# Multiplying the second attention layer's sums by W2 in the second update instead of its rows

### What is the reference?

```python
def gat_layer(h, W, a_src, a_dst, src, dst, concat):
    n = h.shape[0]
    nh, nf = a_src.shape
    hp = (h @ W.T).reshape(n, nh, nf)
    e = (hp[src] * a_src).sum(-1) + (hp[dst] * a_dst).sum(-1)
    e = jnp.where(e > 0, e, NEG_SLOPE * e)
    e_max = jax.ops.segment_max(e, dst, num_segments=n)
    ex = jnp.exp(e - e_max[dst])
    e_sum = jax.ops.segment_sum(ex, dst, num_segments=n)
    alpha = ex / (e_sum[dst] + 1e-16)
    out = jax.ops.segment_sum(hp[src] * alpha[..., None], dst, num_segments=n)
    return out.reshape(n, nh * nf) if concat else out.mean(axis=1)
...
h = jax.nn.relu(gat_layer(x, W1, a1_src, a1_dst, src, dst, True))
return gat_layer(h, W2, a2_src, a2_dst, src, dst, False)
```

### What was edited?

The feature stage no longer multiplies by W2: it multiplies each tile by the two score columns only, and stores the rows after ReLU, which ScalarE applies in one instruction per turn from SBUF to SBUF. The second update transposes each tile of gathered sums, multiplies it by W2, and VectorE adds the product times the reciprocal. The normalisation there moves to ScalarE, and x + xn goes to a tile of its own. The rows stored for the last layers are 257 wide instead of 513; the last layers gather x + xn from the output.

```diff
-SW = 2 * D + 1
+SW = D + 1
...
-        wh = sb(c, nc, "f_wh", [P, KC, EW2])
+        wh = sb(c, nc, "f_wh", [P, KC, 2])
...
-        php = [ps(c, nc, f"f_php{n}", [P, 512]) for n in range(4)]
+        php = [ps(c, nc, f"f_php{n}", [P, 512]) for n in range(2)]
...
-            for out, in_ in ((wh[:, :, 0:D], T["W2_t"].rearrange("(c p) n -> p c n", p=P)),
-                             (wn[:, :, :], T["W2"].rearrange("(c p) n -> p c n", p=P)),
+            for out, in_ in ((wn[:, :, :], T["W2"].rearrange("(c p) n -> p c n", p=P)),
                              (aa[:, :, :], T["a2"].rearrange("(c p) n -> p c n", p=P))):
                 sp.dma_start(out, in_).then_inc(S["par"], 16)
 
             def load(t):
                 after(sp, S["pt"], (t - NS + 1) * EU)
+                after(sp, S["relu"], t - NS + 1)
                 sp.dma_start(s_t[:, t % NS], from_edge[:, t * EU:t * EU + EU, :]).then_inc(ins[t % NS], 16)
 
...
             for t in range(turns):
                 if t + NS < turns:
                     load(t + NS)
-                sp.wait_ge(S["hp"], t * EU + EU)
+                sp.wait_ge(S["relu"], t + 1)
+                sp.wait_ge(S["hp"], t + 1)
                 sp.dma_start(to_edge[:, t * EU:t * EU + EU, :], hp_t[:, t % NS]).then_inc(outs[t % NS], 16)
...
                 pe.wait_ge(S["tr"], i + 1)
-                after(pe, S["hp"], i - 3)
+                t, j = i // EU, i % EU
+                if j == 0:
+                    after(pe, S["hp"], t - 1)
                 for k in range(KC):
-                    o = pe.matmul(php[i % 4][:, 0:EW2], tr_t[:, i % 2, k, :], wh[:, k, :], start=(k == 0), stop=(k == KC - 1))
+                    o = pe.matmul(php[t % 2][:, 2 * j:2 * j + 2], tr_t[:, i % 2, k, :], wh[:, k, :], start=(k == 0), stop=(k == KC - 1))
                 o.then_inc(S["mm"], 1)
 
         @block.scalar
         def _(act):
             for i in range(ET):
+                t = i // EU
+                if i % EU == 2:
+                    after(act, outs[t % NS], 16 * (t // NS))
+                    act.activation(hp_t[:, t % NS, :, 0:D], s_t[:, t % NS, :, 0:D], ACT.Relu).then_inc(S["relu"], 1)
...
-                for i in range(t * EU, t * EU + EU):
-                    v.wait_ge(S["mm"], i + 1)
-                    v.tensor_copy(hp_t[:, t % NS, i % EU, :], php[i % 4][:, 0:EW2]).then_inc(S["hp"], 1)
-                v.wait_ge(S["hp"], t * EU + EU)
+                v.wait_ge(S["mm"], t * EU + EU)
+                v.tensor_copy(hp_t[:, t % NS, :, D:EW2], php[t % 2][:, 0:2 * EU].rearrange("p (i h) -> p i h", h=2)).then_inc(S["hp"], 1)
+                v.wait_ge(S["hp"], t + 1)
...
 def second_update(nc, T, C):
-    NB = 4
+    NB, NR = 5, 4
...
         @block.sync
         def _(sp):
             sp.dma_start(wr[:, :], T["ffn_wr"].rearrange("d o -> (d o)").partition_broadcast(P)).then_inc(S["par"], 16)
             sp.dma_start(br[:, :], T["ffn_br"].partition_broadcast(P)).then_inc(S["par"], 16)
...
+            sp.dma_start(wh[:, :, :], T["W2_t"].rearrange("(c p) n -> p c n", p=P)).then_inc(S["par"], 16)
+
+            def load(g):
+                after(sp, S["row"], g - NB + 1)
+                sp.dma_start(x_t[:, g % NB], rows(T["x2"], g)).then_inc(ins[g % NB], 16)
+
+            for g in range(NB):
+                load(g)
+            for g in range(G):
                 sp.wait_ge(S["row"], g + 1)
...
+                sp.dma_start(rows(T["sel"], g), row_t[:, g % NR]).then_inc(outs[g % NR], 16)
+                sp.dma_start(rows(T["out"], g), out_t[:, g % NR]).then_inc(outs[g % NR], 16)
+                if g + NB < G:
+                    load(g + NB)
+            for b in range(NR):
+                sp.wait_ge(outs[b], 32 * len(range(b, G, NR)))
 
         @block.gpsimd
         def _(pool):
             for g in range(G):
...
+                after(pool, S["var"], g - NB + 1)
                 for j in range(J):
...
+                    pool.indirect_dma_start(ag_t[:, g % NB, j, :], None, T["sums2"],
+                                            bass.IndirectOffsetOnAxis(ap=C["last_i"][:, g * J + j:g * J + j + 1], axis=0))\
+                        .then_inc(got[g % NB], 16)
+
+        @block.tensor
+        def _(pe):
+            pe.wait_ge(S["par"], 48)
+
+            def turn(i):
+                g, j = i // J, i % J
+                if j == 0:
+                    pe.wait_ge(got[g % NB], 16 * J * (g // NB) + 16 * J)
+                after(pe, S["tr"], i - 1)
+                for k in range(KC):
+                    o = pe.transpose(pt[i % 2][:, k, :], ag_t[:, g % NB, j, k * P:(k + 1) * P], C["ident"][:, :])
+                o.then_inc(S["pt"], 1)
+
+            turn(0)
+            for i in range(G * J):
+                if i + 1 < G * J:
+                    turn(i + 1)
+                g, j = i // J, i % J
+                pe.wait_ge(S["tr"], i + 1)
+                if j == 0:
+                    after(pe, S["sum"], g - 1)
+                for k in range(KC):
+                    o = pe.matmul(po[g % 2][:, j, :], tr_t[:, i % 2, k, :], wh[:, k, :], start=(k == 0), stop=(k == KC - 1))
+                o.then_inc(S["mm"], 1)
 
         @block.scalar
         def _(act):
...
+            def turned(g):
+                for i in range(g * J, g * J + J):
+                    act.wait_ge(S["pt"], i + 1)
+                    after(act, S["mm"], i - 1)
+                    act.copy(tr_t[:, i % 2], pt[i % 2][:, :, :]).then_inc(S["tr"], 1)
+
+            def root(g):
+                act.wait_ge(S["var"], g + 1)
+                act.activation(sd[:, g % 3], ve[:, g % 3], ACT.Sqrt).then_inc(S["std"], 1)
+
+            def norm(g):
+                act.wait_ge(S["rs"], g + 1)
+                after(act, outs[g % NR], 32 * (g // NR))
+                for j in range(J):
+                    i = act.activation(row_t[:, g % NR, j, 0:D], x_t[:, g % NB, j, :], ACT.Identity, bias=nb[:, g % 2, j:j + 1],
+                                       scale=rs[:, g % 2, j:j + 1])
+                i.then_inc(S["xn"], 1)
+
+            turned(0)
+            turned(1)
+            root(0)
+            for g in range(G):
+                if g + 2 < G:
+                    turned(g + 2)
+                if g + 1 < G:
+                    root(g + 1)
+                norm(g)
 
         @block.vector
         def _(v):
...
+            step = Steps(v, S["step"])
+            v.wait_ge(S["par"], 48)
+
+            def variance(g):
+                x, ag = x_t[:, g % NB], ag_t[:, g % NB]
+                v.wait_ge(ins[g % NB], 16 * (g // NB) + 16)
+                v.wait_ge(got[g % NB], 16 * J * (g // NB) + 16 * J)
+                step.then(v.tensor_scalar(rz[:, :], ag[:, :, D], 1e-16, None, ALU.add))
                 step.then(v.reciprocal(rz[:, :], rz[:, :]))
+                v.wait_ge(S["mm"], g * J + J)
                 for j in range(J):
...
+                    i = v.scalar_tensor_tensor(x[:, j, :], po[g % 2][:, j, :], rz[:, j:j + 1], x[:, j, :], ALU.mult, ALU.add)
+                i.then_inc(S["sum"], 1)
+                v.wait_ge(S["sum"], g + 1)
+                for j in range(J):
+                    i = v.bn_stats(stats[:, j, :], x[:, j, :])
                 step.then(i)
...
+                for j in range(J):
+                    i = v.bn_aggr(mv[:, g % 3, j, :], stats[:, j, :])
+                step.then(i)
+                v.tensor_scalar(ve[:, g % 3], mv[:, g % 3, :, 1], LN_EPS, None, ALU.add).then_inc(S["var"], 1)
+
+            def scales(g):
                 v.wait_ge(S["std"], g + 1)
...
+                after(v, S["xn"], g - 1)
+                step.then(v.reciprocal(rs[:, g % 2], sd[:, g % 3]))
+                v.scalar_tensor_tensor(nb[:, g % 2], mv[:, g % 3, :, 0], -1.0, rs[:, g % 2], ALU.mult, ALU.mult).then_inc(S["rs"], 1)
+
+            def write(g):
+                x, row = x_t[:, g % NB], row_t[:, g % NR]
+                v.wait_ge(S["xn"], g + 1)
+                after(v, S["row"], g)
                 for j in range(J):
                     i = v.scalar_tensor_tensor(junk[:, j, :], row[:, j, 0:D], 1.0, wr[:, :], ALU.mult, ALU.mult,
                                                accum_out=wt[:, j:j + 1])
                 step.then(i)
                 step.then(v.tensor_scalar(wt[:, :], wt[:, :], br[:, 0:1], None, ALU.add))
                 v.tensor_copy(cols(C["wsel"], g), wt[:, :])
...
+                v.tensor_copy(row[:, :, D], wt[:, :])
+                v.tensor_tensor(out_t[:, g % NR], x, row[:, :, 0:D], ALU.add).then_inc(S["row"], 1)
+
+            variance(0)
+            for g in range(G):
+                scales(g)
+                if g + 1 < G:
+                    variance(g + 1)
+                write(g)
...
                     a = n * J + j
                     pool.indirect_dma_start(xe[:, n % NX, j, :], None, T["sel"],
                                             bass.IndirectOffsetOnAxis(ap=C["row_i"][:, 0, a:a + 1], axis=0)).then_inc(x_in[n % NX], 16)
```

(71 more changed lines are left out.)

### What did one profiled run look like?

One profiled execution on the slowest core, in us unless ns is written; L12 is line 12 of the kernel. 1 busy time (PEld: TensorE's weight loads), 2 busy tenths in 40 slices (PEclk: granted clock), 3 DMA queues, 4 the chain that ended last, 5 costly groups with the idle time before them and its releaser, 6 DMA issues. The chain is left out here.

```text
span 4777.6 us, 51441 instructions
## 1 busy us (share of the span) xinstructions
PE 3426.2 (72%) x14805; PEld 2537.6 (53%) x14805; DVE 2903.3 (61%) x8282; ACT 1559.5 (33%) x3628; POOL 1958.8 (41%) x1953
## 2 busy tenths in 40 slices
PE   6867656657988999687759985977662000699998
PEld 5655535544665666444437774866551000656666
DVE  7889948861133122499958996758776998800001
ACT  2268833331122122377743331323332000022221
POOL 0066647777750000377747630027542442022221
PEclk9977768878999999899979997989996555599999
DMA  7889868743135122488957754768885887021110
GB/s 245 289 301 321 295 177 271 245 158 110 36 90 157 36 63 63 141 284 278 274 183 235 230 169 166 245 215 301 294 279 206 283 282 234 10 74 59 59 53 29
DMA packets 302140, 888.49 MB, mean 186 GB/s; under 512 B 64870, under 2 KB 113355, under 8 KB 296737
## 3 DMA queue, kind: packets, MB, share of 16 engines
q1 hardware_dynamic: 203200, 637.69, 38.9%
q0 software_dynamic: 93184, 221.17, 16.5%
q10 hardware_dynamic: 5472, 26.15, 1.3%
HBM read 452.11 MB, written 442.68 MB: 187 GB/s over the span
## 5 line engine op out<-in xcount | busy, mean ns | idle before, releaser
L1693 PE MATMUL m_py<-m_w,m_ht 128*112 128x256 f32 x1856 | 405.4, 379 | 0.0
L1677 PE MATMUL m_ph<-m_xt,m_w 128*128 128x448 f32 x928 | 367.4, 555 | 36.4 <-ACT m_xt L1726 28.1
L979 POOL DMA_INDIRECT e_msg<-t_z,k_lane_i x235 | 245.2, 1043 | 335.3 <-POOLq L92 227.0
L1848 POOL DMA_INDIRECT d_yg<-t_y,k_from x160 | 168.5, 1053 | 502.8 <-POOLq L92 454.1
L1693 PEld LDWEIGHTS m_py<-m_w,m_ht 128*112 128x112 f32 x1856 | 326.1, 177 | 69.9
L2509 DVE TENSOR_TENSOR n_yt<-n_py,n_b 128x1024 f32<-128x1024 f32 x20 | 24.5, 1225 | 530.5 <-PE n_py L2474 530.5
L1731 ACT ACTIVATE m_ht<-m_ph,m_b 128x448 f32<-128x448 f32 x224 | 133.2, 635 | 642.4 <-PE m_ph L1677 418.7
L1750 DVE TENSOR_SCALAR m_ht<-m_ph,m_b 128x448 f32<-128x448 f32 x224 | 145.5, 680 | 296.6 <-PE m_ph L1677 294.8
L2296 PE MATMUL s_pc<-s_cnt,k_ones 128*128 128x7 f32 (+1 forms) x26 | 7.7, 368 | 437.1 <-DVE s_cnt L2318 400.8
L1100 POOL DMA_INDIRECT e_msg<-t_hp,k_src_pos x235 | 243.3, 1035 | 136.3 <-DVE e_run L1222 71.3
L1743 DVE TENSOR_TENSOR m_yt<-m_py,m_b 112x1024 f32<-112x1024 f32 x56 | 68.3, 1220 | 376.7 <-PE m_py L1693 375.5
(11 more groups left out here) (405 smaller groups left out, 8965.2 us busy)
## 6 DMA issues: line engine op xcount, KB each, us to landing
t_sums<-e_run SPq DMA_DIRECT2D x94, 660.0 KB, 3.9
t_sel<-g_row SPq DMA_DIRECT2D x40, 1026.0 KB
f_s<-t_sums SPq DMA_DIRECT2D x47, 660.0 KB
t_hp<-f_hp SPq DMA_DIRECT2D x47, 645.0 KB, 3.3
t_sums<-e_run SPq DMA_DIRECT2D x47, 645.0 KB, 5.6
t_slots<-h_blank ACTq DMA_DIRECT2D x38, 672.0 KB
m_xe<-t_slots SPq DMA_DIRECT2D x56, 448.0 KB, 5.0
t_y<-m_yt SPq DMA_DIRECT2D x56, 448.0 KB
```

Of the source, the lines that this page charges most:

```text
L979: pool.indirect_dma_start(msg[:, i % NM, :], None, table, bass.IndirectOffsetOnAxis(ap=C["lane_i"][:, i, 0:1], axis=0)).then_inc(g_in[i % ...
L1677: i = pe.matmul(ph[f % 2][:, 0:NW], w1[:, k, c_, f * P:(f + 1) * P], xt[:, c_, :], start=(c_ == 0), stop=(c_ == KC - 1))
L1693: i = pe.matmul(py[b][0:R, j, :], ht[:, b, f, j * R:(j + 1) * R], w2[:, k, f, :], start=(f == 0), stop=(f == FC - 1))
L1848: pool.indirect_dma_start(yg_t[:, g % NY, j, :], None, T["y"], bass.IndirectOffsetOnAxis(ap=C["from"][:, g * J + j:g * J + j + 1], axis=0))\
```

### How long did it take before?

| | before |
|---|---|
| profiled execution, its time / its span | 4779.54 us / 4777.6 us |
| granted TensorE clock, mean | 0.865 |
| busy: PE / DVE / ACT / POOL | 72% / 61% / 33% / 41% |
| feature stage, first to last multiplication by W2 (L2089) | 2927.3 to 3185.4 us |
| second update, first to last normalisation (L2223) | 3680.6 to 4040.3 us |
| last layers, first DMA to last scatter | 4175.8 to 4768.2 us |
| ScalarE: PSUM to SBUF with ReLU, 128x256 (L2097) / square, 128x1024 (L401) | 384 ns / 1057 ns |
| one turn's DMA of the feature stage: load / store | 660 KB / 645 KB |

### What happened to the run time?

The kernel now needs 0.82% more time.

The changed kernel takes 4824.88 us (median of 4 runs, 4813.76 to 4832.16) against 4783.8 us before: ratio 1.0082, 95% interval 1.0064 to 1.0100. It is slower by 41 us.

What follows compares the result with a forecast made beforehand. It took TensorE to bound the feature stage and last layers, and VectorE the second update. Sum: 4784 - 40 (feature stage) + 42 (second update) + 10 (its start) + some 10 (clock below full) = 4805 us; range 4750 to 4860.

Steps and rivals of the forecast that it cites:

- the two terms: Feature stage: some 40 us saved, less some 10 for the clock; second update: some 42 us lost, plus 10 at its start.
- The kernel gets slower, about 4805 us: Whole kernel: 4805 us against 4784 before; chance 0.60 of being slower by over 0.2%.
- The feature stage saves some 40 us: Feature stage: 0.7 us of TensorE per tile, a turn of five tiles 4.6 us instead of 5.5, over 47 turns.
- If the clock drops part of the way: Feature stage: a TensorE clock below full, as 0.77 at 70% busy, saves less; some 10 us added to the sum.
- ScalarE's normalisation is exposed: Second update: VectorE waits per group for ScalarE's root (0.2 us) and four normalisations (about 0.53 us each), 2.4 us.
- VectorE keeps about 7.9 us of work: Second update: four normalisations leave VectorE, one small operation comes; with the wait 10.3 us per group, some 42 us more over 40.
- 10 for the start: Second update: the first group also waits for its transposes and products, some 10 us.
- TensorE fits beside that even at a reduced clock: Second update: TensorE's 4.3 us of work per group fits beside the 10.3 us group, barely at a reduced clock.
- The last layers hide their additional gathers: Last layers: they stay bound by TensorE, and the additional gathers add no time.

### Why the direction was right and the two terms were not

The main cause of the slowdown is double. In the feature stage the granted TensorE clock fell from 1.00 to 0.50 when the products shrank from 258 columns to two: the stage went from 259 to 276 us, although most of its multiplication was gone. In the second update VectorE stood still for 2.24 us in each of 40 groups, 89 us in all, because ScalarE's normalisation was issued behind a root that waits for VectorE's own variance: the stage went from 411 to 434 us. Each was shown by taking it alone away. Products of 102 columns instead of two, the further ones unused, brought the clock back to 1.00 and the kernel to 4745.0 us, normalising before the root brought it to 4746.0 us, and both together to 4664.1 us; the kernel before took 4791.7 us beside these three. (The changed kernel's 4824.9 us was measured beside 4783.8 us.)

- *The kernel gets slower, about 4805 us.* Right in direction; measured 4824.9 us. The direction was in part luck. The forecast had 30 us saved in the feature stage (40, less 10 for the clock) and 52 us lost in the second update; the profiles show 17 and 23 us lost, so the two terms were off by 47 and by 29 us, in opposite directions. Had the feature stage saved what was forecast, the kernel would have been faster: with the clock at 1.00 there, it took 4745.0 us against 4791.7 us.
- *The feature stage saves some 40 us, since a tile needs 0.7 us of TensorE at full clock.* Wrong, and this is the step that failed: the stage lost 17 us. The price of a two-column product was read from eight of them behind an idle TensorE, about 0.22 us each, and halved on the assumption of full clock. The stage ran at that unhalved price throughout: six weight loads in 1.17 us per tile, some 0.2 us apart. With the clock at 1.00 the 0.7 us came out: with 102 columns a tile took 0.68 us without waits and the stage 199 us, 60 us less than before and more than the 40 forecast.
- *If the clock drops part of the way, as to 0.77 where TensorE is busy 70% of the time, less is saved: 10 us.* This was the right danger at the wrong price. By the forecast TensorE had 3.5 us of work in a turn of 4.6 us, so it expected gaps and a clock between the levels. The records show the reverse: with two columns TensorE is busy 265 of 265 us at 0.50, and with 102 columns 167 of 195 us at 1.00. The busy share of the records did not tell the clock here. The Trainium skill ("TensorE: Matmul & The Clock Gate", Part 1) says that a clock gate sets one of two levels by how busy the engine has been, throttled by default. Both levels stand in the trace, but that page's label for the lower one, idle, does not fit a stage whose records have no gap.
- *ScalarE's normalisation is exposed: root and four operations, 2.4 us per group.* Right: 2.24 us of standing still per group. In one group of the trace, the last input of the normalisation was ready at 3898.2 us; ScalarE stood idle for 4.42 us until the variance came, began the root at 3902.29 us and only then the normalisation, at 3902.41 us. In the Trainium skill ("TensorE: Matmul & The Clock Gate", Part 1, on engine queues) ScalarE's queue is strictly first in, first out. The trace agrees.
- *VectorE keeps about 7.9 us of work, so a group takes 10.3 us and the stage loses 42 us, plus 10 for the start.* The term was mis-sized. Without the wait a group took 7.42 us, so the work had been put 0.5 us too high, and with the wait the groups cost 0.44 us more than before (9.63 against 9.19), 17 us over the stage and not 42. The 9.2 us that the forecast started from held some 0.5 us that the changed stage no longer spends: with VectorE normalising as before and W2 in this stage, a group took 8.66 us. What spent them is known only in part. The start cost 10 us more, as forecast (51 against 41 us from the last store of sums to the first x + xn), and the end 4 us less.
- *TensorE fits beside that even at a reduced clock.* Right: at a clock of 0.84 VectorE waited for the products once, 7.5 us before the first group.
- *The last layers hide their additional gathers.* Right: from their first gather to the end of the span they took 601.0 us before and 601.8 us after.

### What carries over to other kernels?

Here a matmul made narrower by 256 of its 258 columns saved nothing, because the clock fell with it. Where weight loads remain, price the narrow form at the lower clock first, and read the granted clock of the stage after; a busy share of 100% did not show it here. Work moved to another engine's queue costs whatever stands ahead of it there: before moving it, follow the program order of that queue and ask which of the earlier instructions waits for the engine that will wait for the result. The two losses went away with wider products and two exchanged lines, without giving up the change: 4664.1 us against 4791.7 us before.

### What was not expected of the hardware?

More columns made the same number of instructions faster: 940 products over 102 columns instead of two, and the stage ran 77 us shorter (199.4 against 276.0), with the granted clock at 1.00 instead of 0.50. The weight loads follow the clock too: their records are 192 ns at 1.00 and 333 ns at 0.50, and so they are at one and the same width, 285 to 337 ns in the first tiles with 102 columns and 186 to 192 ns once the clock had risen.

Part of VectorE's time in the second update before depended on the form of the program. In the groups of instructions of the kernel before, one small copy appears in two forms, 36 times inside the hardware loop and four times in the unrolled end:

```profile
L2231 DVE COPY k_wsel<-g_wt 128x4 f32 x36 | 13.3, 369 | 6.0 <-DVE g_wt L2230 2.5
...
L2231 DVE COPY k_wsel<-g_wt 128x4 f32<-128x4 f32 x4 | 0.7, 170 | 0.1
```

In the loop it takes 369 ns, outside 170 ns; after the change, where the stage is unrolled, all 40 take 170 ns. With VectorE normalising as before and W2 in this stage, the unrolled group took 8.66 against 9.19 us, some 21 us in 39 steps. This copy and the one behind it (L2232) took 25.7 us in all before and 13.4 us in that run, so they hold 12 of the 21 us. The unrolling was not tried by itself, so how much of the 0.53 us it accounts for stays open.
